# Macaron block on eight cores: both FFN stages rewritten (small loads packed and first, a row-tiled fp32 gather, the first bias by TensorE, layers interleaved)

## The chip, the cores and the metric
One Trainium2 chip; one program runs on all 8 NeuronCores, which exchange nothing. Each core has TensorE (PE), VectorE (DVE), ScalarE (ACT), GpSimd (POOL) and SyncE (SP), which here only starts DMAs. The metric is the device time in microseconds of the slowest core.

## The reference
x (4 batches of 1024 tokens, width 128, fp32) goes through three steps. `_layernorm` is (x - m) / sqrt(v + 1e-5).

```python
x = x + 0.5 * ffn(layernorm(x)); x = x + attention(layernorm(x)); x = x + 0.5 * ffn(layernorm(x))
# ffn: groups of 32 neighbouring tokens (n), 32 experts x 4 sets (e, s), inner size 32 (f)
logits = einsum('bntd,des->bntes', grouped, Wc) + bc + tie
perm = (logits == max(logits, axis=-3)).astype(x.dtype)        # one token of each group for each (e, s)
permuted = einsum('bntd,bntes->bnesd', grouped, perm)
inner = relu(einsum('bnesd,esdf->bnesf', permuted, W1) + b1)
result_permuted = einsum('bnesf,esdf->bnesd', inner, W2) + b2
result = einsum('bnesd,bntes->bntd', result_permuted, perm)
```
The attention is causal with 16 heads of 64, ALiBi distances and two null keys per head.

## The kernel before
Two cores share a batch. Each has all 1024 tokens of it in SBUF, as 8 tiles of 128, its own 512 first. The first FFN runs on all 8 tiles (keys need them), the attention and the second FFN (4 tiles) on its own. The three stages are three blocks with a barrier between them; `ffn(...)` writes the code of both FFN stages, and `opening` puts the loads, constants and weight splits of the whole kernel in the first. Every engine has its own list of instructions in program order and waits on semaphores; nothing reorders them, so the order of the code is the order on each engine.

One FFN stage, on its names: DVE takes statistics of x and a Newton rsqrt (`rsqrt`, eight small dependent operations), makes z, and ACT and POOL split it into zh + zl (two fp32r parts, so that the gather runs in two single-pass products). PE turns z (ps banks), ACT copies zT, PE makes the logits (experts and sets on partitions, tokens in columns), DVE adds bias and tie (L345), takes the group maxima (L349) and compares (L353: permT). PE turns permT; ACT and DVE place its four 32-row blocks in a zeroed `taken` (L283), so that one matmul with 512 columns gathers all four groups of a tile; G holds the gathered tokens. The first layer (L248) is 128 matmuls on 32-column weights, four side by side; DVE adds b1 into `raw` (L371) and ACT applies relu into the four diagonal blocks of `hb` (L316), zeroed by POOL (L183). The second layer (L237) is 32 matmuls of 128 x 128 weights; DVE adds b2 and writes R (L364), single elements at a stride of ES. PE turns R (L269), ACT and DVE copy (L322, L376), PE gives the rows back by permT (L258), DVE updates x (L380). In the second FFN there are 64 columns, and `TWICE` doubles them to 128. `keep_clock` (L82) issues 128 x 128 products that nobody reads. PE's expert layers wait for `experts_loaded`, and the end of the first block waits for the loads of wo, dist and wqT, and for the split of the qkv weights `w_all` into wh (ACT, L1165) and wl (POOL, L1139).

Of the kernel before, what the change touches and what calls it, by code (L numbers as in the profile page):

```python
# [20 lines left out]
P = 128  # L21
# [11 lines left out]
def rsqrt(nc, dve, step, out, v, tmp, tmp2):  # L33
# [14 lines left out]
    done(nc.vector.scalar_tensor_tensor(tmp2, tmp, -10 / 3, tmp, ALU.add, ALU.mult))  # L48
    done(nc.vector.scalar_tensor_tensor(out, tmp2, 5.0, out, ALU.add, ALU.mult))

# [34 lines left out]
def ffn(nc, x, tiles, ident, tie, weights, loaded, pre, opening=None):  # L85

    wc, bcol, w1, b1, w2, b2 = weights
    NE = b1.shape[1]
# [12 lines left out]
    OUTER = 4  # L101
    STEPS = NE // OUTER

    R_BANKS = range(INNER_STEPS, 8)


    TWICE = max(1, P // (NS * NG))
    with ExitStack() as ctx:
# [6 lines left out]
        permT = sb("permT", [P, tiles, P])  # L115
        bn = sb("bn", [P, tiles, 6])
# [4 lines left out]
        tmp2 = sb("tmp2", [P, tiles])  # L121
        z = sb("z", [P, tiles, P])
        zh = sb("zh", [P, tiles, P], F32R)
        zl = sb("zl", [P, tiles, P], F32R)
# [3 lines left out]

        zero = sb("zero", [P, P])
        taken = [sb(f"taken{q}", [P, SIZE, PER, P], F32R) for q in range(PARTS)]  # L130
        raw = sb("raw", [P, NE, NG])
# [4 lines left out]
        zero_made = sem("zero_made")  # L136
        taken_zeroed = sem("taken_zeroed")
        hb_zeroed = sem("hb_zeroed")
        z_ready = sem("z_ready")
        z_high = sem("z_high")  # L140
        z_low = sem("z_low")
# [17 lines left out]
        rt_by = {0: sem("rt_by_act"), 1: sem("rt_by_dve")}  # L159
# [4 lines left out]
        groups = lambda q: slice(SIZE * PER * q, SIZE * PER * (q + 1))  # L164

        twice = lambda a, n: a.unsqueeze(1).to_broadcast([P, TWICE, n]) if TWICE > 1 else a

        h_bank = lambda j: ps[j][:, 0:INNER * TWICE * NG].rearrange("p (e n) -> p e n", e=INNER)
        r_bank = lambda j: ps[R_BANKS[j % len(R_BANKS)]]
        BANKS = [((0, 1, 2), (6, 7, 0, 1)), ((3, 4, 5), (2, 3, 4, 5))]  # L170
        block = ctx.enter_context(nc.Block(pre + "block"))

        if opening:
            @block.sync
            def _(sp):
                opening["sync"](sp)

        @block.gpsimd
# [12 lines left out]
        @block.tensor  # L191
        def _(pe):
            if opening:
                opening["tensor"](pe)
            keep_clock(nc, ident, ps[7][:, 0:P], 15 + tiles)

            for q in range(PARTS):
                turned = ps[BANKS[q][0][0]]
                pe.wait_ge(z_ready, q + 1)
                for t in range(SIZE):  # L200
                    ins = nc.tensor.transpose(turned[:, P * t:P * t + P], z[:, SIZE * q + t, :], ident[:, :])
                ins.then_inc(zT_full, 1)
            if loaded:

                pe.wait_ge(loaded[0], 2 * 16)
            for q in range(PARTS):
                pe.wait_ge(zT_ready, q + 1)
                nc.tensor.matmul(ps[BANKS[q][0][1]][:, 0:SIZE * P], wc[:, :], zT[:, columns(q)], start=True, stop=True).then_inc(logits, 1)  # L208
            keep_clock(nc, ident, ps[7][:, 0:P], 8)
            for q in range(PARTS):  # L210
                chosen = ps[BANKS[q][0][2]]
                pe.wait_ge(perm_ready, q + 1)
                for t in range(SIZE):
                    ins = nc.tensor.transpose(chosen[:, P * t:P * t + P], permT[:, SIZE * q + t, :], ident[:, :])  # L214
                ins.then_inc(perm_full, 1)
            for q in range(PARTS):

                pe.wait_ge(taken_by_act, q + 1)
                pe.wait_ge(taken_by_dve, q + 1)
                pe.wait_ge(z_low, q + 1)  # L220
                for t in range(SIZE):
                    out = ps[BANKS[q][1][t]]
                    nc.tensor.matmul(out[:, :], zh[:, SIZE * q + t, :], taken[q][:, t, :, :], start=True, stop=False)  # L223
                    nc.tensor.matmul(out[:, :], zl[:, SIZE * q + t, :], taken[q][:, t, :, :], start=False, stop=True).then_inc(g_full, 1)  # L224

            def second(j):

                pe.wait_ge(h_ready, (OUTER * j) // INNER + 1)  # L230
# [3 lines left out]
                for k in range(OUTER):  # L234
                    e = OUTER * j + k
                    h = twice(hb[:, e, :, :].rearrange("p s n -> p (s n)"), NS * NG)
                    ins = nc.tensor.matmul(r_bank(j)[:, P * k:P * k + P], w2[:, e, :], h, start=True, stop=True)  # L237
                ins.then_inc(r_full, 1)


            pe.wait_ge(g_kept, tiles)
            if loaded:
                pe.wait_ge(loaded[1], 4 * 16)
            for j in range(INNER_STEPS):
                for k in range(INNER):
                    e = INNER * j + k
                    for s in range(NS):
                        ins = nc.tensor.matmul(h_bank(j)[F * s:F * s + F, k, :], w1[:, NS * e + s, :], twice(G[:, NS * e + s, :], NG), start=True, stop=True)  # L248
                ins.then_inc(h_full, 1)
            for j in range(STEPS):  # L250
                second(j)


            def give(i):
                pe.wait_ge(rt_by[i % 2], i // 2 + 1)
                for g in range(PER):
                    rows = slice(GROUP * g, GROUP * g + GROUP)
                    ins = nc.tensor.matmul(ps[4 + i // SIZE][rows, P * (i % SIZE):P * (i % SIZE) + P], permT[:, i, rows], Rt[:, i, g, :], start=True, stop=True)  # L258
                if i % SIZE == SIZE - 1:
                    ins.then_inc(y_full, 1)  # L260


            pe.wait_ge(r_kept, STEPS)
            for i in range(tiles):
                if i >= 4:

                    pe.wait_ge(rt_by[i % 2], (i - 4) // 2 + 1)
                for g in range(PER):
                    ins = nc.tensor.transpose(ps[i % 4][:, P * g:P * g + P], R[:, PER * i + g, :], ident[:, :])  # L269
                ins.then_inc(rt_full, 1)  # L270
                if i >= 2:
                    give(i - 2)
            give(tiles - 2)
            give(tiles - 1)

        def place(ops, eng, q, of, done):

            eng.wait_ge(perm_full, q + 1)
            chosen = ps[BANKS[q][0][2]]
            copy = {"act": nc.scalar.copy, "dve": nc.vector.tensor_copy}[ops]  # L280
            for g in of:
                rows = slice(GROUP * g, GROUP * g + GROUP)
                ins = copy(taken[q][rows, :, g, :], chosen[rows, 0:SIZE * P].rearrange("p (t e) -> p t e", t=SIZE))  # L283
            ins.then_inc(done, 1)

        def keep_tokens(ops, eng, q, of):

            copy = {"act": nc.scalar.copy, "dve": nc.vector.tensor_copy}[ops]
            for t in of:
                eng.wait_ge(g_full, SIZE * q + t + 1)  # L290
                n = (SIZE * q + t) * PER
                copy(G[:, :, n:n + PER], ps[BANKS[q][1][t]][:, :].rearrange("p (g e) -> p e g", g=PER)).then_inc(g_kept, 1)  # L292

        @block.scalar
        def _(act):
            act.wait_ge(zero_made, 1)
            for q in range(PARTS):
                nc.scalar.copy(taken[q][:, :, :, :].rearrange("p t g e -> p (t g) e"), zero[:, :].unsqueeze(1).to_broadcast([P, SIZE * PER, P])).then_inc(taken_zeroed, 1)
            for q in range(PARTS):
                act.wait_ge(z_ready, q + 1)  # L300
                nc.scalar.copy(zh[:, part(q), :], z[:, part(q), :]).then_inc(z_high, 1)
                act.wait_ge(zT_full, q + 1)
# [950 lines left out]
```

## Time and profile before

| | us |
|---|---|
| time, median of 3 runs (range) | 284.07 (283.65 to 284.47) |
| profiled execution | 283.86 |
| its slowest core, core 3: span (all cores 274.9 to 282.1) | 282.1 |
| core 3, PE busy | 241.8 (86%) |
| core 3, DVE / ACT / POOL busy | 197.3 / 160.9 / 103.5 |
| loads and instructions by DMA | 9.05 MB |

The time is that of the slowest core and of what lies around its span. A busy share is a mean over stages with different limits: what matters for a stage is which wait ends last in it. "issue" as a releaser is time in which an engine waits for nothing that the profile shows.

### The profile page before, as it was taken

How to read it: one execution, taken by the hardware profiler on the slowest of the kernel's cores; microseconds unless marked ns; L12 is line 12 of the kernel's file. 1: busy time of each engine (PE TensorE's matmuls, PEld its weight loads, DVE VectorE, ACT ScalarE, POOL GpSimd, SP SyncE). 2: the span in 40 equal slices, each digit the busy share in tenths (PEclk: the TensorE clock that was granted, in tenths of full speed). 3: DMA queues.
4: the chain of work that ended last, by engine and by line, in shares of the span. 5: the costliest groups of instructions: out<-in, count | busy, mean ns of one | idle time of the engine just before them, and what ended most of it. 6: DMA issues, size and time to landing. Idle time of an engine off the chain costs nothing. (4 is left out here: it accounts for less than half of the span.)

```text
span 282.1 us, 7285 instructions; the slowest of 8 cores (274.9 to 282.1 us)
## 1 busy us (share of the span) xinstructions
PE 241.8 (86%) x2727; PEld 212.2 (75%) x2727; DVE 197.3 (70%) x540; ACT 160.9 (57%) x398; POOL 103.5 (37%) x267
## 2 busy tenths in 40 slices
PE   6487378978757999999999999999999978597794
PEld 6355378677745888988988989889889877386682
DVE  2758138478768868989899799798997781537253
ACT  7116292304262895958959959679588572223601
POOL 6141617311073644647537446365370000210000
PEclk9869859979975899999999999999999999569799
DMA  4799800000000000000000000000000000000001
GB/s 94 190 304 297 297 6 0 2 1 0 2 1 0 0 2 2 1 2 5 0 2 2 0 5 0 2 3 0 2 3 0 2 0 2 0 3 0 6 0 41
DMA packets 4100, 9.05 MB, mean 32 GB/s; under 512 B 1504, under 2 KB 3296, under 8 KB 3680
## 3 DMA queue, kind: packets, MB, share of 16 engines
q1 hardware_dynamic: 4064, 8.58, 10.3%
q8 instruction: 22, 0.36, 0.5%
q14 instruction: 14, 0.11, 0.1%
HBM read 8.31 MB, written 0.26 MB: 30 GB/s over the span
## 5 line engine op out<-in xcount | busy, mean ns | idle before, releaser
L830 ACT ACTIVATE a_prob<-a_prob,a_neg_max 128x1024 f32<-128x1024 f32 (+3 forms) x64 | 52.7, 826 | 28.1 <-DVE a_neg_max L923 28.1
L923 DVE CUSTOM_DVE_ANT_0 a_prob<-a_ring,dist,a_null_min 128x512 f32<-128x512 f32 (+1 forms) x64 | 44.6, 735 | 6.7 <-PE a_ring L706 6.7
L714 PE MATMUL a_ring<-ident,a_prob 128*128 128x128 f32 x320 | 41.1, 276 | 1.6 <-DVE a_probT L909 1.6
L714 PEld LDWEIGHTS a_ring<-ident,a_prob 128*128 128x128 f32 x320 | 35.7, 142 | 5.5 <-issue 3.2
L732 PEld LDWEIGHTS a_outT<-a_probT,a_v 128*64 128x64 f32 x640 | 34.8, 137 | 2.6 <-issue 2.6
L732 PE MATMUL a_outT<-a_probT,a_v 128*64 128x128 f32 x640 | 36.7, 274 | 0.0
L621 POOL TENSOR_TENSOR a_square<-a_vectors 128x512 f32<-128x512 f32 x22 | 22.9, 1040 | 28.9 <-ACT a_vectors L851 26.8
L823 ACT COPY a_probT<-a_ring 128x512 f32<-128x512 f32 (+1 forms) x56 | 26.3, 563 | 8.0 <-PE a_ring L714 8.0
L760 PE MATMUL a_ring<-wh,a_xh 128*128 128x256 f32 (+2 forms) x72 | 25.2, 349 | 1.0 <-DVE a_xl L1004 1.0
L909 DVE COPY a_probT<-a_ring 128x512 f32<-128x512 f32 (+1 forms) x40 | 21.7, 577 | 5.8 <-PE a_ring L714 5.8
L597 POOL TENSOR_TENSOR a_unit<-a_vectors,a_rnorm 128x512 f32<-128x512 f32 x22 | 22.4, 1044 | 8.4 <-DVEq L976 6.9
L702 PE MATMUL a_ring<-a_kh,a_qh 64*128 64x512 f32 (+1 forms) x96 | 21.2, 435 | 3.4 <-DVE a_kl L987 1.8
L82 PEld LDWEIGHTS f_ps<-ident 128*128 128x128 f32 x116 | 17.9, 245 | 6.0 <-issue 3.6
L762 PE MATMUL a_ring<-wh,a_xl 128*128 128x256 f32 (+2 forms) x72 | 22.0, 305 | 0.0
L761 PE MATMUL a_ring<-wl,a_xh 128*128 128x256 f32 (+2 forms) x72 | 21.9, 305 | 0.0
L923 DVE CUSTOM_DVE_ANT_0 a_prob<-a_ring,dist,a_half_min 128x512 f32<-128x512 f32 (+1 forms) x32 | 20.4, 675 | 1.1 <-PE a_ring L706 1.1
L942 DVE SCALAR_TENSOR_TENSOR x<-a_ring,a_rtotal,x 128x128 f32<-128x128 f32 x64 | 17.9, 343 | 4.5 <-PE a_ring L741 4.4
L82 PE MATMUL f_ps<-ident 128*128 128x128 f32 x116 | 18.1, 329 | 3.4 <-POOL ident L1114 2.3
L237 PE MATMUL f_ps<-f_hb,w 128*128 128x128 f32 x128 | 18.6, 318 | 0.0
L704 PE MATMUL a_ring<-a_kl,a_qh 64*128 64x512 f32 (+1 forms) x96 | 18.3, 375 | 0.0
L237 PEld LDWEIGHTS f_ps<-f_hb,w 128*128 128x128 f32 x128 | 18.2, 232 | 0.1
L706 PE MATMUL a_ring<-a_kh,a_ql 64*128 64x512 f32 (+1 forms) x96 | 18.2, 374 | 0.0
(171 smaller groups left out, 482.6 us busy)
## 6 DMA issues: line engine op xcount, KB each, us to landing
w<-in_W SPq DMA_DIRECT2D x2, 2048.0 KB, 13.2
w_all<-in_w_qkv SPq DMA_DIRECT2D x1, 1728.0 KB, 22.9
x<-in_x SPq DMA_DIRECT2D x1, 512.0 KB, 5.1
wo<-in_w_out SPq DMA_DIRECT2D x1, 512.0 KB, 18.7
dist<-in_dist SPq DMA_DIRECT2D x1, 512.0 KB, 22.4
wqT<-in_w_qT SPq DMA_DIRECT2D x1, 512.0 KB, 24.3
out_x<-x SPq DMA_DIRECT2D x1, 256.0 KB, 2.4
wc<-in_Wc SPq DMA_DIRECT2D x1, 64.0 KB, 4.1
```

The source lines that it names most:

```text
L82: nc.tensor.matmul(out, ident[:, :], ident[:, :], start=True, stop=True)
L237: ins = nc.tensor.matmul(r_bank(j)[:, P * k:P * k + P], w2[:, e, :], h, start=True, stop=True)
L597: ops.tensor_tensor(unit[:, g, :, :, :], vectors[:, g, :, :, :], rnorm[:, g, :, :].unsqueeze(3).to_broadcast([P, 4, 2, DH]), ALU.mult).the ...
L621: nc.gpsimd.tensor_tensor(square[:, g, :, :, :], part, part, ALU.mult).then_inc(squared[g], 1)
L714: ins = nc.tensor.transpose(bank[:, P * (j % 4):P * (j % 4) + P], prob[t][:, h, P * j:P * j + P], ident[:, :])
L732: ins = nc.tensor.matmul(outT[own[h], P * t:P * t + P], v[r][:, j, own[h]], probT[t][:, h, P * j:P * j + P], start=(j == 0), stop=(j == ke ...
L760: nc.tensor.matmul(out, xh[:, c], high, start=True, stop=False)
L761: nc.tensor.matmul(out, xh[:, c], low, start=False, stop=False)
L762: ins = nc.tensor.matmul(out, xl[:, c], high, start=False, stop=True)
L823: nc.scalar.copy(probT[t][:, h, c:e], bank[:, 0:e - c]).then_inc(freed[k], 1)
L830: nc.scalar.activation(p, p, ACT.Exp, bias=neg_max[a][:, t, h:h + 1], scale=-1.0, accum_out=row_sum[a][:, t, h:h + 1]).then_inc(exp_done[t ...
L923: nc.vector.tensor_tensor_reduce(out=prob[t][:, h, first:end], in0=bank[:, 0:end - first], in1=dist[:, N - wide(t) + first:N - wide(t) + e ...
```

## The change
The code of an FFN stage is new in most parts; the attention's is the same.

- Loads: x in two halves, one packed tensor for Wc and bc (`choice`), one for all small vectors and the null distances (`small`), then `w_all`, the biases, W1, W2. wo, dist and wqT start after the first bank of the second layer is full (`sync_later`).
- z: DVE makes the first half; ACT makes the second in two steps (centred with nm from POOL, then scaled).
- Gather: no `taken`, zh, zl. perm is copied whole by ACT, and fp32 matmuls on 32 rows each (four row groups, four banks) gather. G and R are written in runs.
- b1 is put in the banks by PE (`first_bias`); relu reads PSUM, three blocks on ACT and one on DVE.
- `first(j)` and `second(j)` alternate, R has 3 banks, the turning 6. No doubled columns in the second FFN.
- `keep_clock` products: 20 (4 in the second FFN), then 4, 4, 3 released by `mark` (after bn_aggr, after the fourth operation of rsqrt, and at its end), then 6; before 23 (19) and 8.
- The split of `w_all` in three parts: casts between ACT's copies of zT, subtractions first in POOL's list after the slopes. In the second FFN POOL's memset of hb comes behind its wait for `mean_ready`.

```diff
 def rsqrt(...)
+    if mark is not None:
+        dve.sem_inc(mark, 1)
...
-    OUTER = 4
+    OUTER = 4 * P // (NS * NG)
+    H_BANKS = (4, 5, 6, 0)
+    R_BANKS = (1, 2, 4)
+    Y_BANKS = (7, 3)
+    BY_ACT = NS - 1
+    TURN_BANKS = (5, 6, 0, 1, 2, 4)
-    TWICE = max(1, P // (NS * NG))
...
         @block.gpsimd
         def _(pool):
-            nc.gpsimd.memset(zero[:, :], 0.0).then_inc(zero_made, 1)
             if opening:
                 opening["gpsimd"](pool)
+            if not opening:
+                pool.wait_ge(mean_ready, 1)
+                nc.gpsimd.tensor_scalar(nm[:, :], mv[:, part(1), 0], -1.0, None, ALU.mult).then_inc(nm_ready, 1)
             nc.gpsimd.memset(hb[:, :, :, :], 0.0).then_inc(hb_zeroed, 1)
-            for q in range(PARTS):
-                pool.wait_ge(z_high, q + 1)
-                nc.gpsimd.tensor_tensor(zl[:, part(q), :], z[:, part(q), :], zh[:, part(q), :].bitcast(F32), ALU.subtract).then_inc(z_low, 1)
...
+                for t in range(SIZE):
+                    for g in range(PER):
+                        rows = slice(GROUP * g, GROUP * g + GROUP)
+                        ins = nc.tensor.matmul(ps[G_BANKS[q][g]][:, P * t:P * t + P], z[rows, SIZE * q + t, :], perm[rows, SIZE * q + t, :], start=True, stop=True)
...
+            def first_bias(j):
+                nc.tensor.matmul(h_bank(j), b1[:, :], ident[0:NE, INNER * j:INNER * j + INNER].unsqueeze(2).to_broadcast([NE, INNER, NG]), start=True, stop=False)
...
+            first(0)
+            first(1)
+            second_of(0)
+            first(2)
+            second_of(1)
+            first(3)
+            second_of(2)
+            second_of(3)
...
+            for i in range(min(tiles, TURNED)):
+                turned(i)
+            for i in range(TURNED, tiles):
+                give(given)
+                turned(i)
...
         @block.scalar
+            for t in range(SIZE, tiles):
+                ins = nc.scalar.activation(z[:, t, :], x[:, t, :], ACT.Identity, bias=nm[:, t - SIZE:t - SIZE + 1])
+            act.wait_ge(rstd_ready, 1)
+            for t in range(SIZE, tiles):
+                ins = nc.scalar.activation(z[:, t, :], z[:, t, :], ACT.Copy, scale=rstd[:, t:t + 1])
             for q in range(PARTS):
+                act.wait_ge(zT_full, q + 1)
+                nc.scalar.copy(zT[:, columns(q)], ps[Z_BANKS[q]][:, 0:SIZE * P]).then_inc(zT_ready, 1)
+                if opening:
+                    opening["scalar_between"](act, q)
+            for q in range(PARTS):
+                act.wait_ge(perm_full, q + 1)
+                nc.scalar.copy(perm[:, part(q), :], ps[PERM_BANKS[q]][:, 0:SIZE * P].rearrange("p (t e) -> p t e", t=SIZE)).then_inc(perm_ready, 1)
...
+        def split_high(act, q):
+            act.wait_ge(qkv_loaded, 16)
+            pairs = slice(3 * q, 3 * q + 3)
+            nc.scalar.copy(wh[:, pairs, :, :], w_all[:, pairs, :, :]).then_inc(qkv_high, 1)
+            if q == 1:
+                pairs = slice(6, HP + 1)
+                nc.scalar.copy(wh[:, pairs, :, :], w_all[:, pairs, :, :]).then_inc(qkv_high, 1)
+                act.wait_ge(slopes_made, 1)
+                act.wait_ge(null_squared, 1)
+                for h in range(2):
+                    nc.scalar.activation(key_scale[DH * h:DH * h + DH, :], slope_inv[DH * h:DH * h + DH, :, h], ACT.Copy, scale=scales[DH * h:DH * h + DH, 0:1])
```

The order on PE, first FFN, from the last matmuls of the gather to the end of the second layer (L248 and L237 are the first and second layer). Before:

```order
L224 MATMUL f_ps<-f_taken,f_zl 128x512
L248 MATMUL f_ps<-f_G,w 32x32 [waits experts_loaded,f1_g_kept]
L248 MATMUL f_ps<-f_G,w 32x32 x127
L237 MATMUL f_ps<-f_hb,w 128x128 [waits f1_h_ready]
L237 MATMUL f_ps<-f_hb,w 128x128 x3
```

Now L235 is the bias, L242 the first layer and L254 the second:

```order
L235 MATMUL f_ps<-ident,b 128x256 [waits f1_g_by_act]
L242 MATMUL f_ps<-f_G,w 32x32 [waits f1_g_by_dve,f1_g_by_act,experts_loaded]
L242 MATMUL f_ps<-f_G,w 32x32 x63
L254 MATMUL f_ps<-f_hb,w 128x128 [waits f1_h_by_dve,f1_h_by_act]
L254 MATMUL f_ps<-f_hb,w 128x128 x3
L254 MATMUL f_ps<-f_hb,w 128x128 [waits f1_h_by_dve,f1_h_by_act]
L254 MATMUL f_ps<-f_hb,w 128x128 x3
L242 MATMUL f_ps<-f_G,w 32x32 x32
```
All 128 matmuls of the first layer stood in a row; now 64 do, and the other two times 32 stand each between eight of the second.

The order on ACT, first FFN, from the copies of zT to the copies of perm. Before, nothing but the placing stood behind the second copy:

```order
L301 CAST f_zh<-f_z 128x512 [waits f1_z_ready]
L303 COPY f_zT<-f_ps 128x512 [waits f1_zT_full]
L283 CAST f_taken<-f_ps 32x4x128 [waits f1_perm_full,f1_taken_zeroed]
L283 CAST f_taken<-f_ps 32x4x128
L283 CAST f_taken<-f_ps 32x4x128 [waits f1_perm_full]
```

Now (L354 copies zT, L359 perm):

```order
L354 COPY f_zT<-f_ps 128x512 [waits f1_zT_full]
L1221 CAST wh<-w_all 128x1152 [waits qkv_loaded]
L354 COPY f_zT<-f_ps 128x512 [waits f1_zT_full]
L1221 CAST wh<-w_all 128x1152 [waits qkv_loaded]
L1224 CAST wh<-w_all 128x1152
L1228 ACTIVATE key_scale<-slope_inv,scales 64x8 [waits null_squared,slopes_made]
L1228 ACTIVATE key_scale<-slope_inv,scales 64x8
L359 COPY f_perm<-f_ps 128x512 [waits f1_perm_full] x2
```
The split and key_scale, which stood behind all relus, are ahead of the copies of perm. null_squared is signalled by DVE's small operations, which now stand behind both comparisons (L407) instead of behind z.

## Rows read from the trace of the kernel before
**Rows 1.** the cores: span and granted clock of core 4
```profile
core 4: 274.9 us, clock 0.956
```
**Rows 2.** core 3 by stage: stretch, us, busy (x instructions), clock, DMA share, GB/s
```profile
0.00:28.80 28.80, 19.48 (x99) 15.17 (x99) 17.45 (x53) 12.05 (x15) 10.62 (x54) 0.88 0.79 223
28.80:49.00 20.20, 13.18 (x321) 12.67 (x321) 9.33 (x12) 10.29 (x19) 9.96 (x25) 0.75 0.28 97
49.00:57.48 8.48, 7.21 (x97) 4.70 (x97) 4.01 (x7) 2.35 (x4) 2.83 (x2) 1.00 0.01 2
...
245.07:260.39 15.32, 13.55 (x74) 11.87 (x75) 9.43 (x33) 5.97 (x12) 3.35 (x4) 0.80 0.01 2
260.39:282.10 21.71, 14.99 (x368) 13.56 (x368) 8.09 (x16) 6.08 (x18) 0.00 (x0) 0.92 0.05 15
```
**Rows 3.** timeline of DVE, first stage: start us, us, engine, line, operation, [idle before]
```profile
5.98 1.64 DVE L70 BATCH_NORM_STATS2 f_bn<-x 128x6 f32<-128x128 f32 x8 [3.88 <-DMA x<-in_x]
...
11.40 3.20 DVE L335 TENSOR_SCALAR f_z<-x,f_mv,f_rstd 128x128 f32<-128x128 f32 x8 [0.15 <-DVEq L39]
```
**Rows 4.** timeline of PE, the expert layers of the first FFN
```profile
28.80 1.25 PE L248 MATMUL f_ps<-f_G,w 128*32 128x32 f32 x120 [0.78 <-DVE f_G L292]
...
34.12 1.94 PE L248 MATMUL f_ps<-f_G,w 128*32 128x32 f32 x128 [4.07 <-issue]
...
37.84 0.34 PE L248 MATMUL f_ps<-f_G,w 128*32 128x32 f32 x8 [1.79 <-issue]
...
38.11 9.69 PE L237 MATMUL f_ps<-f_hb,w 128*128 128x128 f32 x64
```
**Rows 5.** core 3, the two stretches at the low clock
```profile
12.20:19.00 6.80, 5.46 (x13) 2.97 (x14) 3.76 (x12) 2.41 (x4) 4.00 (x37) 0.50 1.00 299
32.70:42.50 9.80, 6.59 (x156) 6.39 (x156) 2.88 (x5) 7.03 (x15) 2.49 (x11) 0.50 0.18 69
```
**Rows 6.** groups by line, first 57.4 us: engine, operation, shapes | busy us, mean ns
```profile
L364 DVE TENSOR_TENSOR f_R<-f_ps,b 128x512 f32<-128x512 f32 x8 | 7.6, 1053 | 2.6 <-PE f_ps L237 2.6
...
L316 ACT ACTIVATE f_hb<-f_raw 32x256 f32<-32x256 f32 x16 | 6.6, 414 | 5.6 <-DVE f_raw L371 5.4
...
L1139 POOL TENSOR_TENSOR wl<-w_all,wh 128x3456 fp32r<-128x3456 f32 x1 | 7.5, 7539 | 7.3 <-ACT wh L1165 7.3
...
L1165 ACT CAST wh<-w_all 128x3456 fp32r<-128x3456 f32 x1 | 3.1, 3074 | 0.0
...
L292 DVE COPY f_G<-f_ps 128x512 f32<-128x512 f32 x4 | 2.8, 692 | 0.6 <-PE f_ps L224 0.5
```
**Rows 7.** the tile w (W1 and W2): issues, start us; then time to landing
```profile
L1100 SPq DMA_DIRECT2D w<-in_W x2: 429/500/571, 7.5 to 8.6; - x2
...
DMA to landing us min/median/max: 10.2/13.2/16.3
```
**Rows 8.** timeline of POOL and DVE where both use SBUF
```profile
245.17 1.80 POOL L183 MEMSET f_hb<- 128x2048 f32 x1
...
246.61 0.39 DVE L330 TENSOR_SCALAR f_var<-f_mv 128x4 f32<-128x4 f32 x1
...
70.91 0.69 DVE L951 TENSOR_TENSOR a_square<-a_vectors 128x512 f32<-128x512 f32 x1 [0.91 <-ACT a_vectors L865]
...
77.43 1.04 POOL L597 TENSOR_TENSOR a_unit<-a_vectors,a_rnorm 128x512 f32<-128x512 f32 x1 [6.87 <-DVEq L976]
...
77.44 2.20 DVE L597 TENSOR_TENSOR a_unit<-a_vectors,a_rnorm 128x512 f32<-128x512 f32 x2 [0.24 <-DVEq L39]
```
**Rows 9.** timeline of PE: second FFN start, two row groups (core 3); second layer (core 4)
```profile
245.07 7.37 PE L82 MATMUL f_ps<-ident 128*128 128x128 f32 x38 [1.05 <-PEq L429]
...
150.84 1.05 PE L741 MATMUL a_ring<-wo,a_oT 64*128 64x128 f32 x16
...
259.22 7.41 PE L237 MATMUL f_ps<-f_hb,w 128*128 128x128 f32 x64
```
**Rows 10.** busy time of the matmuls of line 792 alone (4 columns each)
```profile
58.20:60.00 1.80, 1.78 (x16) 1.78 (x16) 1.00 0.01 5
```

More of the change, by code:

```diff
@@ L115, in ffn @@
         permT = sb("permT", [P, tiles, P])
+        perm = sb("perm", [P, tiles, P])
         bn = sb("bn", [P, tiles, 6])
@@ L209, in _ @@
-            keep_clock(nc, ident, ps[7][:, 0:P], 8)
-            for q in range(PARTS):
-                chosen = ps[BANKS[q][0][2]]
+                if loaded and q == 0:
+                    pe.wait_ge(loaded[0], 16)
+                pe.wait_ge(zT_ready, q + 1)
+                nc.tensor.matmul(ps[LOGIT_BANKS[q]][:, 0:SIZE * P], wc[:, :], zT[:, columns(q)], start=True, stop=True).then_inc(logits, 1)
+            keep_clock(nc, ident, ps[7][:, 0:P], 6)
+            for q in range(PARTS):
+                pe.wait_ge(permT_ready, q + 1)
+                for t in range(SIZE):
+                    ins = nc.tensor.transpose(ps[PERM_BANKS[q]][:, P * t:P * t + P], permT[:, SIZE * q + t, :], ident[:, :])
+                ins.then_inc(perm_full, 1)
@@ L212, in _, with gather @@
+            def gather(q):
                 pe.wait_ge(perm_ready, q + 1)
                 for t in range(SIZE):
[L214 to L224, printed above, removed]
+                    for g in range(PER):
+                        rows = slice(GROUP * g, GROUP * g + GROUP)
+                        ins = nc.tensor.matmul(ps[G_BANKS[q][g]][:, P * t:P * t + P], z[rows, SIZE * q + t, :], perm[rows, SIZE * q + t, :], start=True, stop=True)
+                        if t == SIZE - 1:
+                            ins.then_inc(g_full[g], 1)
@@ L244, in _, with second_of @@
[L244 to L251, printed above, removed]
+            def second_of(block):
+                for j in range(STEPS):
+                    if (OUTER * j) // INNER == block:
+                        second(j)
@@ L260, in give @@
+                if t == SIZE - 1:
                     ins.then_inc(y_full, 1)
             pe.wait_ge(r_kept, STEPS)
[L264 to L272, printed above, removed]
@@ new lines, in _, with keep_tokens, keep_results @@
+            for i in range(given, tiles):
+                give(i)
+        copies = {"act": nc.scalar.copy, "dve": nc.vector.tensor_copy}
+        def keep_tokens(by, eng, q, of):
+            for g in of:
+                eng.wait_ge(g_full[g], q + 1)
+                n = tiles * g + SIZE * q
+                copies[by](G[:, :, n:n + SIZE], ps[G_BANKS[q][g]][:, 0:SIZE * P].rearrange("p (t e) -> p e t", t=SIZE)).then_inc(g_by[by], 1)
+        def keep_results(dve, j):
+            dve.wait_ge(r_full, j + 1)
+            mine = slice(OUTER * NS * j, OUTER * NS * (j + 1))
+            got = r_bank(j)[:, :].rearrange("p (e n) -> p n e", n=NG)
+            nc.vector.tensor_tensor(R[:, :, mine], got, b2[:, mine].unsqueeze(1).to_broadcast([P, NG, OUTER * NS]), ALU.add).then_inc(r_kept, 1)
@@ L327, in _ @@
                 opening["vector"](dve)
-            tile_stats(nc, dve, step, x, tiles, bn, mv)
+            for t in range(tiles):
+                if opening and t % SIZE == 0:
+                    opening["tokens"](dve, t // SIZE)
+                ins = nc.vector.bn_stats(bn[:, t, :], x[:, t, :])
+            ins.then_inc(step, 1)
+            dve.wait_ge(step, 1).then_inc(step, -1)
+            for t in range(tiles):
+                ins = nc.vector.bn_aggr(mv[:, t, :], bn[:, t, :])
+            ins.then_inc(mean_ready, 1)
@@ L1237 @@
     }
+    row = lambda v: np.broadcast_to(v, (P, v.size))
+    col = lambda v: np.resize(v, P)[:, None]
     maps = []
```

304 lines of the change are left out of this document (155 added, 149 removed).

## The prediction
> **What bounds the kernel now.** I read the cores first: the slowest, core 3, spans 282.1 us of the profiled execution's 283.86 us, core 4 only 274.9 [rows 1]. The execution has 1.76 us outside the span and stands 0.2 us under the median of 284.07, so a sum made on core 3 may be set against the median as it is. Then the table by stage [rows 2]: first FFN 57.48 us, second FFN and store the last 37.03 from 245.07 on, attention the 187.59 between. The diff leaves attention alone, so the FFN stages' 94 us are all there is to win. None is full: PE is busy 13.18 of 20.20 us in the expert layers.
>
> The timeline of core 3 tells what ends the waits, one engine at a time. Tokens land at 5.98, z starts at 11.40 [rows 3]. The first expert matmul is at 28.80; I call that time F. Then PE waits 4.07 and 1.79 us for "issue", with 128 matmul records between the two [rows 4]: instructions arrive in pieces of that size (a record is a weight load and a matmul), and one took 3.72 us to come (34.12 to 37.84) while its predecessor was used up in 1.94. Last, the granted clock: 0.50 from 12.2 to 19.0, after PE had stood since 9.2, and 0.50 from 32.7 to 42.5, after the issue stall [rows 5]. So the matmuls of the second layer take 9.69 us, against 7.41 for as many at the high level on core 4 [rows 4, 9].
>
> **Stage one up to F: 28.80 becomes 30.** Statistics of four tiles (half of 1.64 us) now run before the second half of x lands: z at 10.6. ACT makes the other four tiles of z, so the first transposes go at 11.8. The dosed fillers (20, then 4, 4, 3 released by marks) leave PE no gap there, so the logits should run at the high level and the second end at 15.9 instead of 19.1. That is 3.2 us won. They are then lost twice.
>
> ACT now casts the qkv weights between the two copies of zT, and behind the second waits for null_squared, which DVE makes after both is_equals; the copies of perm stand behind that wait. Meanwhile POOL subtracts in three pieces: 7.54/3 = 2.51 us each, from about 14.0 (w_all cast 3.07/3 = 1.02) [rows 6]. What a POOL instruction does to DVE is in [rows 8]. The memset of 245.17 ends at 246.97, and DVE's TENSOR_SCALAR of four elements, begun at 246.61, ends at 247.00: it was held. At 77.44 two TENSOR_TENSORs with both inputs in SBUF take 2.20 us beside POOL's, where one alone takes 0.69: 0.8 lost. So is_equal (two SBUF inputs) waits for the first subtraction (16.5, done 17.2), the second for the second (19.7, done 20.4), nsq and ns for the third (22.9), null_squared 23.8, key_scale 24.4, perm copied 25.0 and 25.6. The Trainium skill, SBUF — State Buffer, "Who interferes with whom", states the rule: the pair of ports is locked for a whole instruction by a DVE operation in a two-port mode, or by one with two SBUF inputs against a GpSimd operation that reads SBUF. By that rule, the trace agrees.
>
> The gather: 32 fp32 matmuls on 32 rows each. On the full array 0.232 us each (7.41/32) is 7.4; with two row groups side by side 8 matmuls took 1.05, so 0.131 each [rows 9]; four groups lie between 2.1 (0.066) and 4.2. I take 2.1 at the high level, the halving continued; but PE has had next to nothing to do since 17, so twice that: ends near 29, copies of G 1.0, F = 30. Its lower end is the weights: W landed 10.2 and 16.3 us after issues at 7.5 and 8.6 [rows 7], the last at 24.9; now 6.8 MB are ahead of and with W2, at about 300 GB/s and with no gap, 22.7 us from 2.5 on plus landing: 26.5. Upper end 33. The Trainium skill, TensorE: Matmul & The Clock Gate, Part 3, gives 3.07 times for four row tiles. By it the gather costs 7.4/3.07 = 2.4 at the high level, and F is 0.6 later.
>
> **Stage one after F: 28.7 becomes 19.1.** By steps: first(0), 64 records, 0.64 (120 in 1.25); three relus on ACT 1.27 (0.414 each, fewer than the 4 of before; no DVE add ahead, since PE puts in the bias); 32 matmuls of the second layer 7.41; first(2) and first(3) between them 1.3; the last keep 0.69. With waits 11.4. The keep is 1.053 now because it writes single elements 512 bytes apart; the copies of G write runs of four and take 0.692, and the new keep writes runs of 16 [rows 6]. Between 0.69 and 1.05 only the last of eight is on the path: 0.4 at most. Stalls: a piece of 128 records used to be eaten in 1.25 to 1.94 us against 3.7 for the next. Interleaved, a piece spans 64 records of first and 16 to 32 slow ones, about 3.5 to 4.3, so 0 to 1 remains; the three loads that SP now starts after the first second-layer bank (wo, dist, wqT, 1.5 MB, 5 us) can stretch one fetch as the loads did at 30. I take 0.6; bounds 0 and 4. Clock: PE works from 25 on, so 0.5 for a low rest; bounds 0 and 5. Sum 12.5 instead of 20.2. The loads end about 10 us after F, before the stage does.
>
> Turning and giving back took 8.2 us of the third stretch of [rows 2] (8.48 with the barrier), PE waiting on a copy before each give. Six banks let six turns run ahead. A turn is 4 records of 0.116: 6 x 0.46 = 2.8, two more with gives 1.35, last DVE copy 0.7, last give 0.4, two x updates less overlap: 6.3. With 0.3 for the barrier the stage ends at 49.1 instead of 57.48: **-8.4**.
>
> **Stage three.** Its start trades alike: before, 19 fillers (38 records, 7.37 us) hold PE until 252.1 or so, 7.1 in [rows 9], though z is ready at 5.2 to 5.7; placing taken and the split matmuls go. But POOL's 1.80 us memset now waits for mean_ready, so it starts at the moment when DVE needs two TENSOR_SCALARs: held until 3.5 instead of 2.1. That is 1.4 us later (bounds 0 and 1.8) [rows 8]. By steps: z at 6.8, logits at 11, two halves of argmax, fillers, perm and G about 4.2: expert layers at 15.2, now 15.32. Bounds 12.5 and 18.
>
> After it: first(0) 0.64, three relus 0.97, second layer 7.41, first(2), first(3) 1.3, waits 0.1, keep 0.69 = 11.1; an issue stall of 1.2 (2.05 before; bounds 0 and 4); turning 3.5 (4.15 before). 15.8 instead of 18.4. The doubled columns go, 64 instead of 128. At 128 a record takes 7.41/64 = 0.116 us, and 16 records of only 4 columns (L792) took 1.78 us at a granted clock of 1.00, 0.111 each [rows 10]: the weight load sets the pace, so I count 0. Bounds: 3.7 less if columns alone cost, 7.4 more if the low clock comes with the thinner stream. **-2.7** with the start.
>
> Sum: 283.86 - 8.4 - 2.7 = 272.8. I say **273.0**.
>
> **Rivals.**
> - Nothing holds DVE, F is the landing of the weights at 26.5 and PE stays at the high level: 3.5 less, 1.4 less in stage three: 268. For it: the reduce and the logits' add have one SBUF input at most. Against: [rows 8]. 22 in 100.
> - The clock falls in the gaps of both FFN stages and comes back late: another 5 us at half speed in each, 2.5 of path each, and F at 31: 279. For: the level came back only after 9.8 us at 32.7. 15 in 100.
> - The gather's row groups don't overlap, or instructions stall as before: 7.4 instead of 2.1 in stage one and half of it in three, partly at the low level, or four stalls of 2 to 4 us: 280. Against: 1.05 for two [rows 9]. 8 in 100.
> - Slower than before: with 64 columns instead of 128, and fillers dosed, PE stays at 0.50 through both FFN stages from F on. Then the second layers cost 7.4 more each, turning and first layers 3 each, and starts 2 each: 24.8 more than my sum, 298. It needs over 11 us of that, so the low level for 22 us of expert work, to pass 284. Against: core 4, with the same thin first layers, has 0.956 over its run [rows 1]. 4 in 100.
> - The change doesn't shorten the slowest core, because attention (187.6 here, core 4's whole span is 7.2 less) draws a worse clock: plus 3. It only widens the range.
>
> **How the numbers follow.** Forecast 51 in 100, rivals as given. The range 266 to 280 leaves out the slow rival and the ends of the others. No change within 0.3% (0.9 us, what a measurement can tell) needs an 11 us miss: 0.02. Slower 0.04, faster 0.94.
>
> **What would show it.** Right: no issue stall over 1.5 us in the first layers; DVE's is_equal stretched to the end of a POOL subtraction in the first stage; DVE's L42 or L389 of the second FFN near 2 us long or late; second layer 7.4 at clock 1.0; attention at 49. Wrong: F under 27.5 or over 33, attention starting after 53, or the second FFN longer than 34 us.

## The result, and the profile after

The changed kernel takes **291.62 us** (median of four executions, 290.02 to 294.51), the kernel before 283.86 beside it: ratio 1.026, interval 1.016 to 1.036. It is slower; whether by more than 2% the interval leaves open. I had said 273.0. Medians here count all executions, ratios and their intervals only fast ones: neither die over 1% longer at a lower granted clock than the other, and within 1.5% of the kernel's fastest. The profiled execution took 290.02 us. Its cores:

```profile
core 0: 286.1 us, clock 0.885
...
core 4: 280.8 us, clock 0.918
...
core 6: 288.3 us, clock 0.899
```

Each is longer than it was before and has a lower granted clock, core 4 too [rows 1]. F is the first expert matmul of an FFN. Core 6, the slowest, by stages; a stretch ends at F, at the end of the second layer, where attention starts, where its last x update ends, at the second FFN's F, and at the end. Columns as in [rows 2]:

```profile
0.00:33.56 33.56, 23.52 (x166) 20.57 (x166) 17.91 (x45) 12.19 (x23) 19.76 (x70) 0.85 0.68 202
33.56:46.20 12.64, 10.65 (x321) 9.96 (x320) 6.57 (x11) 4.49 (x12) 1.96 (x8) 1.00 0.36 128
46.20:54.23 8.03, 6.19 (x97) 5.03 (x97) 4.76 (x7) 2.35 (x4) 0.04 (x1) 1.00 0.00 0
54.23:240.63 186.40, 172.34 (x1771) 155.01 (x1771) 148.67 (x420) 124.11 (x330) 77.00 (x185) 0.96 0.01 2
240.63:258.38 17.75, 14.01 (x95) 11.88 (x95) 9.18 (x29) 3.98 (x12) 1.97 (x2) 0.72 0.00 0
258.38:288.30 29.92, 23.32 (x369) 21.80 (x368) 6.19 (x12) 4.38 (x14) 0.00 (x0) 0.60 0.04 11
```

Attention is what it was. The first FFN is shorter, the second much longer, at clock 0.72 and 0.60. That isn't core 6's own trouble; read from the timelines of all eight cores (median, lowest to highest, us):

| | before | after | forecast |
|---|---|---|---|
| F of the first FFN | 27.8 (25.4–28.9) | 31.9 (30.8–33.6) | 30 |
| attention starts | 56.1 (54.6–57.5) | 52.2 (51.1–55.3) | 49.1 |
| attention lasts | 186.3 (184.2–189.6) | 186.4 (184.1–189.5) | same |
| attention's end to F of the second FFN | 15.2 (14.1–15.6) | 16.5 (15.1–17.8) | 15.5 |
| F to the last x update | 16.8 (16.5–18.4) | **25.5 (25.2–26.8)** | 15.8 |

The forecast of 15.2 for the fourth row counted from the stage's first instruction, 0.3 us behind attention's end (on core 6 at 240.95, not 240.63). So 3.9 us were won in the first FFN and 10 lost in the second. PE there, core 6:

```profile
240.95 3.39 PE L86 MATMUL f_ps<-ident 128*128 128x128 f32 x16 [1.05 <-PEq L481]
...
258.38 1.28 PE L242 MATMUL f_ps<-f_G,w 128*32 128x16 f32 x126
261.59 0.29 PE L242 MATMUL f_ps<-f_G,w 128*32 128x16 f32 x2 [1.93 <-issue]
261.81 3.68 PE L254 MATMUL f_ps<-f_hb,w 128*128 128x64 f32 x16
265.42 1.06 PE L242 MATMUL f_ps<-f_G,w 128*32 128x16 f32 x64
...
271.00 7.09 PE L254 MATMUL f_ps<-f_hb,w 128*128 128x64 f32 x32
278.87 3.67 PE L295 MATMUL f_ps<-ident,f_R 128*128 128x128 f32 x16 [0.79 <-DVE f_R L332]
```

16 second-layer records take 3.68 us, 0.23 each, twice the 0.116 of [rows 9]. From 261.59 to the end of the second layer PE has work without a break. The window over the stretch at the low clock, which begins within the 1.93 us in which PE waits for "issue" and lasts until the last x update at 284.9:

```profile
260.90:284.80 23.90, 22.04 (x242) 20.63 (x242) 5.79 (x11) 3.58 (x11) 0.00 (x0) 0.50 0.01 2
```

PE is busy 22.04 of 23.90 us and the granted clock is 0.50. In the kernel before PE had such a low stretch after F on one core of eight, for 3.4 us; now all eight have one, of 20.5 to 23.9 us.

### The profile page after: what moved, and what is told of

Its sections match the earlier page's. It is cut to its first block and busy times, and to the rows that moved or that the text cites. A ratio compares the mean times of both kernels' runs of the same rounds, so it can differ in the third digit from the quotient of the medians.

```text
span 288.3 us, 7440 instructions; the slowest of 8 cores (280.8 to 288.3 us)
## 1 busy us (share of the span) xinstructions
PE 250.0 (87%) x2815; PEld 224.3 (78%) x2815; DVE 193.3 (67%) x524; ACT 151.5 (53%) x395; POOL 100.7 (35%) x265
## 5 line engine op out<-in xcount | busy, mean ns | idle before, releaser
L673 POOL TENSOR_TENSOR a_square<-a_vectors 128x512 f32<-128x512 f32 x22 | 22.9, 1042 | 29.1 <-ACT a_vectors L903 26.7
L812 PE MATMUL a_ring<-wh,a_xh 128*128 128x256 f32 (+2 forms) x72 | 25.3, 351 | 1.4 <-DVE a_xl L1056 1.1
L86 PEld LDWEIGHTS f_ps<-ident 128*128 128x128 f32 x116 | 20.4, 271 | 6.9 <-issue 2.4
L86 PE MATMUL f_ps<-ident 128*128 128x128 f32 x116 | 21.2, 360 | 5.0 <-POOL ident L1164 2.2
L254 PE MATMUL f_ps<-f_hb,w 128*128 128x128 f32 (+1 forms) x128 | 22.5, 352 | 2.0 <-issue 1.2
L754 PE MATMUL a_ring<-a_kh,a_qh 64*128 64x512 f32 (+1 forms) x96 | 20.2, 415 | 3.5 <-DVE a_kl L1039 1.9
L254 PEld LDWEIGHTS f_ps<-f_hb,w 128*128 128x128 f32 x128 | 21.3, 261 | 2.4 <-issue 1.3
L975 DVE CUSTOM_DVE_ANT_0 a_prob<-a_ring,dist,a_half_min 128x512 f32<-128x512 f32 (+1 forms) x32 | 20.4, 675 | 0.8 <-PE a_ring L758 0.8
L332 DVE TENSOR_TENSOR f_R<-f_ps,b 128x512 f32<-128x512 f32 x12 | 8.3, 692 | 17.7 <-PE f_ps L254 17.7
L823 PE MATMUL a_ring<-ident,a_unit 128*128 128x128 f32 x96 | 15.4, 286 | 3.3 <-DVE a_unit L649 3.3
## 6 DMA issues: line engine op xcount, KB each, us to landing
w_all<-in_w_qkv SPq DMA_DIRECT2D x1, 1728.0 KB, 12.4
```

The costliest lines, as they stand in the source:

```text
L86: nc.tensor.matmul(out, ident[:, :], ident[:, :], start=True, stop=True)
L254: ins = nc.tensor.matmul(r_bank(j)[:, NS * NG * k:NS * NG * (k + 1)], w2[:, e, :], hb[:, e, :, :].rearrange("p s n -> p (s n)"), start=Tru ...
L673: nc.gpsimd.tensor_tensor(square[:, g, :, :, :], part, part, ALU.mult).then_inc(squared[g], 1)
L812: nc.tensor.matmul(out, xh[:, c], high, start=True, stop=False)
L975: nc.vector.tensor_tensor_reduce(out=prob[t][:, h, first:end], in0=bank[:, 0:end - first], in1=dist[:, N - wide(t) + first:N - wide(t) + e ...
```

## Experiments: the second FFN

Is it the second layer's thin stream of 64 columns (A), the dosed fillers (B) or the first layers' 16 columns (C)? "A core falls" means that its granted clock goes from 1.00 to 0.50 near F. Each median stands beside one of the kernel before on the same chip.

**Second layer doubled again.**

```diff
-    OUTER = 4 * P // (NS * NG)
+    OUTER = 4
+    TWICE = P // (NS * NG)
...
+                    h = h.unsqueeze(1).to_broadcast([P, TWICE, NS * NG])
```

> The changed kernel with one thing undone: in the second FFN the second layer streams each token column twice (128 columns per matmul in eight steps of four experts, instead of 64 in four steps of eight), as the kernel before did; only the first copy is kept. In the changed kernel all eight cores spend 25.2 to 26.8 us from the first expert matmul of the second FFN to the last x update (16.5 to 18.4 before), the second layer 14.0 to 14.4 us at granted clock 0.50 although PE never stands. Theory A (the thin matmuls keep the clock at 0.50: with 64 columns PE counts as half idle): the second layer falls to 7.4 to 9, the stretch to 16.5 to 19 us, the kernel to 281.5 to 285. Theory B (the clock was lost by the dosed fillers and the gaps at the start of the stage and comes back late whatever streams): second layer stays at 13 to 14.4, kernel 290 to 292. Theory C (what counts are the 16-column matmuls of the first layers, which stay thin here): the clock is low for the first 10 us of the stretch and comes back then, some 3 to 4 us gained, 287 to 288.

284.29 us against 282.67, ratio 1.001 (0.995 to 1.007). F to the last x update: 18.1 (15.6 to 19.4). Core 0:

```profile
259.38 3.78 PE L258 MATMUL f_ps<-f_hb,w 128*128 128x128 f32 x16
263.10 1.06 PE L243 MATMUL f_ps<-f_G,w 128*32 128x16 f32 x64
264.08 2.62 PE L258 MATMUL f_ps<-f_hb,w 128*128 128x128 f32 x16
...
267.30 3.84 PE L258 MATMUL f_ps<-f_hb,w 128*128 128x128 f32 x32
```

0.236 us each, then 0.164, then 0.120: the clock still falls near F, on six cores, but is back after 3.4 to 6.8 us instead of 20 to 24. A, with a rest for C. B, which forecast 290 to 292 here, is out.

**Both layers doubled.**

```diff
-        h_bank = lambda j: ps[H_BANKS[j]][:, 0:INNER * NG].rearrange("p (e n) -> p e n", e=INNER)
+        h_bank = lambda j: ps[H_BANKS[j]][:, 0:INNER * TWICE * NG].rearrange("p (e n) -> p e n", e=INNER)
...
+                            g = g.unsqueeze(1).to_broadcast([P, TWICE, NG])
```

> As the run before, and the first layers of the second FFN are doubled too (32 columns instead of 16, and twice the columns in the bias). Theory A: within 1 us of the run with the second layer alone. Theory B: 290 to 292. Theory C: this one gets the whole gain, 281.5 to 284, and the run with the second layer alone only half of it.

282.51 us, ratio 1.000 (0.996 to 1.004). 15.7 us after F (15.1 to 17.7); one core of eight falls. The whole loss behind F is undone: 15.7 for the 15.8 that I had forecast.

**Thin, with the old fillers.**

```diff
-            keep_clock(nc, ident, ps[7][:, 0:P], 20 if opening else 4)
-            for m, products in enumerate((4, 4, 3)):
+            keep_clock(nc, ident, ps[7][:, 0:P], 20 if opening else 19)
+            for m, products in enumerate((4, 4, 3) if opening else (0, 0, 0)):
```

> The changed kernel with its thin second layer; only the fillers at the start of the second FFN are given back as before the change: 19 in a row instead of 4, then 4, 4 and 3 released by marks. Theory A: the start may be 0 to 1 us different, the second layer stays at 14 to 14.4 us and the clock at 0.50 after the first expert matmul, 290 to 293. Theory B: the clock is at the high level when the expert layers begin and stays there; second layer 7.4, kernel 281 to 285.

292.46 us, ratio 1.032 (1.024 to 1.041). F comes 15.2 us after attention instead of 16.5, and then six cores show 25.1 to 25.6 us after F as A says, but cores 1 and 4 show 15.8, with the second layer as B says. Core 4, its last 32 second-layer records and the window from F to the x update:

```profile
258.92 3.79 PE L254 MATMUL f_ps<-f_hb,w 128*128 128x64 f32 x32
...
251.30:267.20 15.90, 13.62 (x370) 12.44 (x368) 6.10 (x12) 4.38 (x14) 0.00 (x0) 1.00 0.01 3
```

The same thin instructions, 0.118 us each at clock 1.00 from end to end. Thin matmuls are not slow in themselves, nor do they pull the clock down always.

**The kernel before, made thin.**

```diff
-    TWICE = max(1, P // (NS * NG))
+    TWICE = 1
...
-                    ins = nc.tensor.matmul(r_bank(j)[:, P * k:P * k + P], w2[:, e, :], h, start=True, stop=True)
+                    ins = nc.tensor.matmul(r_bank(j)[:, P * k:P * k + NS * NG], w2[:, e, :], h, start=True, stop=True)
```

> The kernel before, with one thing changed: no doubled columns in the second FFN (first layers 16 instead of 32, second layer 64 instead of 128). Its fillers, its order and its gather stay. Theory A: the second layer goes from 7.4 to 14 us and the time to 291 to 294. Theory B: no change, 283.5 to 284.5. If columns as such cost time at the high clock, it would get faster, up to 3.7 us: 280.

290.39 (288.94 to 291.65) against 282.67 (280.28 to 285.59). Taking out the doubled columns alone makes the old kernel about as slow as the new. Again two kinds of cores, two that stay at the high level and six that fall, for 17.0 to 20.5 us; core 6 and core 5:

```profile
262.17 7.36 PE L237 MATMUL f_ps<-f_hb,w 128*128 128x64 f32 x64
```

```profile
262.84 13.84 PE L237 MATMUL f_ps<-f_hb,w 128*128 128x64 f32 x64
```

7.36 with 64 columns and 7.41 with 128 [rows 9]: at the high clock columns cost nothing, as forecast. At the low one 13.84.

**First layers doubled, second thin** (the second diff above without the first).

> The changed kernel with only the first layers of the second FFN doubled (32 columns instead of 16); its second layer stays thin (64 columns). With thin first layers the clock fell near the first expert matmul on 6 to 8 of 8 cores whatever the second layer was, and with both layers doubled on 1 of 8; once low, a thin second layer stayed at 0.50 for some 20 us and a doubled one for 3 to 7 us. Theory F (the first layers make it fall, the second only decides how long it stays): at most 2 of 8 cores fall, the others need 15.5 to 16.5 us after the first expert matmul with a second layer of 7.4 to 7.9, and the kernel is at 281 to 284 when no core falls, near 290 when one does. Theory G (the thin second layer makes the clock fall by itself): 6 or more of 8 cores at 24 to 26 us, kernel 290 to 292.

Seven cores need 15.7 to 17.4 us after F; core 0 falls 2.7 us after its F and needs 25.3. Core 2 and core 0, the last 32:

```profile
263.64 3.79 PE L258 MATMUL f_ps<-f_hb,w 128*128 128x64 f32 x32
```

```profile
274.95 7.09 PE L258 MATMUL f_ps<-f_hb,w 128*128 128x64 f32 x32
```

The kernel takes 283.85 to 293.32 us (median 290.20, before 284.72), too wide a spread for a verdict on its time. In the profiled execution, 293.32, core 0 spans 291.6 us and the other seven 275.2 to 279.5: the kernel waits for its slowest core, and one that falls is enough. Theory F, as far as one trace shows it: the second layer decides how long the low level stays, and the first layers have a part in whether it comes. How large a part stays open (below).

## Experiments: the starts of both FFNs

All of these have both layers of the second FFN doubled, so that run is what to compare with: ratio 1.000, F of the first FFN at 32.4, attention from 55.1, F of the second 17.2 us after attention's end (medians of its cores). The chips differ (the kernel before takes 282.67 us there, 285.22 and 284.72 here), so compare ratios and not the times themselves.

**The memset behind z.**

```diff
             if not opening:
...
+                pool.wait_ge(z_ready[0], 1)
             nc.gpsimd.memset(hb[:, :, :, :], 0.0).then_inc(hb_zeroed, 1)
```

In the changed kernel, core 6, DVE and POOL:

```profile
242.49 1.93 DVE L389 TENSOR_SCALAR f_var<-f_mv 128x4 f32<-128x4 f32 x1
```

```profile
242.43 0.23 POOL L190 TENSOR_SCALAR f_nm<-f_mv 128x2 f32<-128x2 f32 x1 [10.35 <-DVE f_mv L386]
242.60 1.80 POOL L191 MEMSET f_hb<- 128x2048 f32 x1
```

> The changed kernel with both layers of the second FFN doubled again, and POOL's memset of hb in the second FFN waits for DVE's half of z instead of for the means. In the changed kernel it starts in the moment in which DVE needs its small TENSOR_SCALARs, and the first of them takes 1.93 us instead of 0.17 on every core. Theory H (DVE is held by the port): that instruction takes 0.17 to 0.25 us again, the first expert matmul of the second FFN comes 1.2 to 1.8 us earlier after the end of attention (median 17.2 to about 15.7), kernel 0.5 to 1.8 us faster than the run with both layers doubled. Rival (the start is set by ACT's half of z and by the low clock): the instruction is short, but the start stays at 16.8 to 17.4.

280.65 us against 285.22: ratio 0.986 (0.979 to 0.993). On core 0:

```profile
241.22 0.19 DVE L401 TENSOR_SCALAR f_var<-f_mv 128x4 f32<-128x4 f32 x1
```

```profile
245.00 1.81 POOL L193 MEMSET f_hb<- 128x2048 f32 x1 [3.61 <-DVE f_z L406]
```

Four elements in 0.19 us instead of 1.93, and F 14.9 us after attention's end instead of 17.2: 2.3 us, where H had forecast 1.2 to 1.8. H holds. The ratio fell by 0.014, some 4 us, which is more, but 2.3 us lies within what the two intervals allow. The Trainium skill, SBUF — State Buffer, "Who interferes with whom", says that whoever comes first of DVE in a two-port mode and GpSimd has the pair for its whole instruction. By that rule, the trace agrees: in the changed kernel POOL's work began at 242.43, DVE's at 242.49 (close, as POOL's times are rough), and DVE's ended with the memset, at 242.49 + 1.93 = 244.42 beside 242.60 + 1.80 = 244.40.

**And the old fillers** (this diff and that of the fillers).

> As the run before, and the second FFN begins with 19 fillers in a row instead of 4, then 4, 4, 3 by marks. With the fillers alone given back the start was 15.2 us on seven of eight cores, with the memset still in its place; so the theory that the clock in the logits and the gather sets the start expects 14 to 14.5 here, the theory that the two losses are the same one 15.2. Against the run with both layers doubled: 2 to 3 us less or 1.5 to 2 us less.

284.05 us, ratio 0.994 (0.988 to 0.999), against 0.986 without them: some 2 us worse, though the intervals overlap. F comes after 15.8, not 14.9, and seven of eight cores fall near it, so that the rest takes 17.8 us instead of 15.9. Both forecasts missed. The fillers are queued ahead of z: on core 7 DVE's half of z is done 5.3 us into the stage, and the first transpose starts at 7.0, against 6.3 without the 19.

**The qkv split behind the copies of perm.**

```diff
-                if opening:
-                    opening["scalar_between"](act, q)
             for q in range(PARTS):
                 act.wait_ge(perm_full, q + 1)
...
+            if opening:
+                for q in range(PARTS):
+                    opening["scalar_between"](act, q)
```

The chain that I had forecast for the first FFN, in the changed kernel, core 0: ACT, POOL, DVE, then ACT and PE.

```profile
13.49 1.15 ACT L1221 CAST wh<-w_all 128x1152 fp32r<-128x1152 f32 x1 [0.15 <-DMA w_all<-in_w_qkv]
...
14.73 8.69 POOL L1174 TENSOR_TENSOR wl<-w_all,wh 128x1152 fp32r<-128x1152 f32 x3 [6.49 <-ACT wh L1221]
...
16.22 1.70 DVE L407 TENSOR_TENSOR f_permT<-f_L,f_top 128x512 f32<-128x512 f32 x1
...
19.34 1.61 DVE L407 TENSOR_TENSOR f_permT<-f_L,f_top 128x512 f32<-128x512 f32 x1
20.87 2.62 DVE L1196 TENSOR_TENSOR nsq<-nk 64x64 f32<-64x64 f32 x1
...
24.11 0.61 ACT L1228 ACTIVATE key_scale<-slope_inv,scales 64x8 f32<-64x8 f32 x2 [6.36 <-DVE ns L1203]
24.73 1.07 ACT L359 COPY f_perm<-f_ps 128x512 f32<-128x512 f32 x2
25.36 3.73 PE L229 MATMUL f_ps<-f_perm,f_z 32*128 32x128 f32 x64 [3.70 <-ACT f_perm L359]
```

> The changed kernel with both layers of the second FFN doubled, and in the first FFN ACT casts the qkv weights and makes key_scale behind the two copies of perm instead of between and behind the copies of zT; POOL's three subtractions come later with them. In the changed kernel DVE's two comparisons take 1.6 to 1.7 us instead of 0.69 and nsq 2.6 instead of 0.1 beside POOL's subtractions, and ACT waits 6.4 us for null_squared before it copies perm. Theory D (this chain sets F): perm is copied 3 to 4 us earlier, near 21, the gather ends near 25 and F is 27 to 28.5 instead of 30.2 to 33.6; attention starts 3 to 4 us earlier. Rival W (the weights set F): perm is copied as early, but F stays where the expert weights land, 30 or later, and the stage gains under 1 us.

281.91 against 285.22: 0.987 (0.981 to 0.993). Comparisons 0.69, nsq 0.21, perm copied by 20.4, F 29.4 (28.0 to 29.6). D for F, but not in full: the casts now stood ahead of ACT's copies of G, and PE waited for those. That attention starts earlier is not shown. It starts at 52.4 here, and in the seven runs whose first FFN is the changed kernel's F has medians of 31.3 to 32.4, but attention starts at anything from 51.9 to 55.1. F to attention took 20.6 us in the changed kernel and takes 23.0 here. Core 6, ACT and PE:

```profile
24.05 2.05 ACT L332 COPY f_G<-f_ps 128x512 f32<-128x512 f32 x4
```

```profile
19.68 2.07 PE L230 MATMUL f_ps<-f_perm,f_z 32*128 32x128 f32 x64
25.22 3.63 PE L236 MATMUL f_ps<-ident,b 32*128 32x256 f32 x8 [3.47 <-ACT f_G L332]
```

**Memset, fillers and split at once** (the three diffs).

> Both layers of the second FFN doubled, its memset behind z, its fillers in a row, and the first FFN's split behind the copies of perm, all in one. If the parts add up: 2 to 3 us (start of the second FFN) and 3 to 4 us (first FFN) less than the run with both layers doubled, 276 to 278, faster than the kernel before by 2%. If attention gives a part of it back, or the weights set F: 279 to 281.

280.31 us, ratio 0.985 (0.978 to 0.991): no better than the memset alone (0.986). It lies within the second forecast, but for a reason that neither names: with the fillers in it, seven cores fall again near F, and F of the second FFN comes after 15.5 us.

**Memset behind z, split behind ACT's copies of G**, no fillers.

```diff
                 keep_tokens("act", act, q, range(0, PER, 2))
+            if opening:
+                for q in range(PARTS):
+                    opening["scalar_between"](act, q)
```

> Both layers of the second FFN doubled, its memset behind z, and ACT casts the qkv weights and makes key_scale behind its copies of G, not ahead of them (ahead of them these copies came 4 us late, at 24.1 instead of 20.3, and F stayed at 28.0 to 29.6). If the weights' landing is what is left, F is 26.5 to 27.5 and the kernel 278.5 to 280.5. If the low clock after the longer gap ahead of F takes it back, F is as early but attention starts where it did in the changed kernel, 51 to 54, and the kernel stays at 280 to 281.5.

**278.10 us** against 284.72: ratio 0.974 (0.970 to 0.979), faster than both kernels. F is 28.2 (27.1 to 29.1), attention starts at 51.1 (48.0 to 55.4), F of the second FFN comes after 14.4. Neither story is right as written: F is later than 26.5 to 27.5, attention starts where the second story has it, and the time is just under the first one's range. What ends the wait ahead of F now, core 1:

```profile
28.71 1.94 PE L247 MATMUL f_ps<-f_G,w 128*32 128x32 f32 x128 [3.68 <-DMA w<-in_W]
```

The landing of the weights, which I had put at 26.5. Here the 128 matmuls begin at the low level: 1.94 us, against 1.32 on core 6 of the changed kernel. Between F and attention every core is at 0.50 for 3.6 to 11.4 us (median 6.1); in the changed kernel six of eight are never there. So of the 3.7 us that F has gained on the changed kernel (31.9), attention keeps 1.1 (51.1 for 52.2).

**Ten fillers in that wait.**

```diff
             first_bias(3)
+            if opening:
+                keep_clock(nc, ident, ps[7][:, 0:P], 10)
```

> As the run before, with ten more fillers on PE behind the first FFN's four bias matmuls, where PE waits for the expert weights. If the gap ahead of F is what lowers the clock in the expert layers, they stay at the high level: F the same or up to 1.5 us later, and 19 to 20 us from F to attention instead of 22 to 24: attention at 46.5 to 48, kernel 277 to 279. If the low level was fixed by the gap before (gather and copies), the fillers run at 0.50 themselves (0.46 us each instead of 0.23) and only cost: F 1 to 2 us later, kernel 280 to 282.

279.35, ratio 0.980 (0.974 to 0.986); not to be told from the run above, whose interval it meets. Attention starts at 50.7. The low stretch around F is 3.4 us on six cores and absent on two, instead of 6.8 or 10.3, but four cores have one after 37 us, as three had before: neither story as written.

## Why the prediction was wrong, step by step

- **The step that failed** is one term of stage three: "64 instead of 128 columns, I count 0", with "7.4 more if the low clock comes with the thinner stream" as its bound. The columns cost 9.7 us instead (25.5 from F to the last x update, for 15.8). On core 6 it is 10.7: 7.0 in the second layer (14.4 for 7.4), 0.3 in each of two first layers (1.06 for 0.74), 1.7 in turning (3.67 for 1.97), 0.7 in giving back (1.94 for 1.28) and 0.7 in the issue stall (1.93 for 1.2). The cause is the thinner stream: with both layers doubled again the stretch takes 15.7 us, and the old kernel without its doubled columns takes 290.39. What failed is the step from "the weight load sets the pace" to "no cost": the pace at the high level was right (7.36 for 7.41), but the same stream kept the low level, once there, for 17 to 24 us. I had worked the bound out, and then gave the rival that says it 4 in 100. My reason against it was core 4's clock of 0.956; but there the second FFN's columns were doubled, those of its first layers too, so that row said nothing of a stream that isn't. That rival had the place and the mechanism right for the second FFN only (the first kept 128 columns, and on core 6 a clock of 1.00 after F; the low level lasted to 37 on two cores), and the fillers were no part of it.
- **Sum.** Core 6 against my terms: first FFN 5.1 more (54.23 for 49.1), attention 0.9 less (186.7 for 187.6), start of the second 2.2 more (17.4 for 15.2), after its F 10.7 more (26.5 for 15.8), the store 0.1 more: 17.2, and 272.8 + 17.2 = 290.0 for 290.02.
- **Stage one up to F**: the holds came as forecast (perm copied at 25.3 and 25.8 on core 0, forecast 25.0 and 25.6). The gather took 3.73 at the low clock (4.2) and 2.07 at the high (2.1). F was 30.84 there, 0.8 late. On core 6 w_all landed at 16.0, not 13.5 as on core 0, POOL's first subtraction began at 17.2 instead of the 14.0 that I had taken, and the chain behind it gave 33.6, past my upper bound. The term that was mis-sized is that landing: 9.9 us after the issue on core 0, 12.4 on core 6.
- **Stage one after F**: 19.5 to 22.5 us for 19.1. The sum up to the end of the second layer was right on the six cores that stayed at the high level (11.5 to 13.0 for 12.5; 14.5 on the two others). The mis-sized term is turning and giving back: 8.0 us on all eight cores, where I had 6.6 with the barrier. My -8.4 was also taken from core 3, which had the longest first FFN of the eight (57.5; median 56.1). Attention did start after 53 on three cores, one of the signs of "wrong" that I had named. The issue stalls were 0.3 to 1.8 us on seven cores here and 1.5 to 2.2 in the second FFN, for the 0.6 and 1.2 that I had put in.
- **Stage three up to F**: the hold was there, 1.93 for the 2 I had expected; its price was 2.3 us, not 1.4 (17.2 against 14.9 in the two runs that differ in it alone).
- **Rivals.** That nothing holds DVE: wrong, by the rows above. The clock falling in the gaps, 279: the fall was there, its length was not. Row groups that don't overlap: wrong, 2.07 us for 64 records. A worse clock in attention: no, it lasts 186.4 us for 186.3.

## What to carry to other kernels

Before you take out work that seems to be idle width, look at the clock of the stretch at both widths: what costs nothing at the high level may be what brings the high level back. A kernel on eight cores pays for the one that falls, so count cores, not means. And a small instruction that waits for the same event as a neighbour's long memset is best kept apart from it.

## What the runs showed that I had not expected

What the same stream got depended on the level at which it began. At 1.00 the thin second layer (64 columns) ran at 1.00 to its end (7.4 to 7.8 us, eleven cores of three kernels); at 0.50 it stayed there for 17 to 24 us with PE busy nearly throughout; with 128 columns it was back after 3.4 to 6.8 us. The Trainium skill, TensorE: Matmul & The Clock Gate, "What's actually happening", says that the clock is granted by how busy PE has been of late. The busy time that the profile counts can't be that measure here, as the level stayed at 0.50 for 23.90 us of which PE was busy 22.04.

What makes it fall near F is open in part. With 16 columns in the first layers it fell there on 26 of 32 cores of four kernels. With 32 it fell on 1 of 8 before the change and on 1, 1, 1 and 0 of 8 in four of the experiments, but on 7 and 7 of 8 with the old fillers and the late memset, on 5 of 8 in the fastest kernel, whose second FFN is instruction for instruction that of a run with 1 of 8, and on 3 of 8 with ten more fillers in the first FFN. So width is not all of it.

The traces show two kinds of fall. One comes 0.7 us before to 0.9 us after F, only with both layers doubled, mostly in those last four runs; where in time the stage begins was not varied by itself. The other comes 2.5 to 6.2 us after F, and it goes with the issue stall behind the first 117 or 126 expert matmuls. In the changed kernel and its variants, the 22 cores that fell then had stood for 1.38 to 2.26 us; the 43 that did not fall near F had stood for 1.27 us or less, but for one with 1.44. With the second layer alone doubled, cores 2 and 5 stood for 0.87 and 0.88 us and stayed at the high level; the other six stood for 1.66 to 2.26 and fell. Core 5, then core 0:

```profile
256.55 0.23 PE L243 MATMUL f_ps<-f_G,w 128*32 128x16 f32 x2 [0.88 <-issue]
```

```profile
259.17 0.29 PE L243 MATMUL f_ps<-f_G,w 128*32 128x16 f32 x2 [1.89 <-issue]
```

The stall alone is not it either: in the kernel before it is 1.7 to 2.2 us, behind some 215 matmuls, and one core of eight fell; made thin, with 1.8 to 2.4, six did. No run changed the stall by itself, so that it makes the clock fall is not shown. It is the rival that I left untested.

Four row groups of fp32 matmuls ran 64 records in 2.07 us, 0.032 each, 3.6 times the pace of the full array's 0.116 [rows 9]. The Trainium skill, TensorE: Matmul & The Clock Gate, Part 3, gives 3.07 for four row tiles with 512 columns; here, with 128, the measurement decides.
